# The attention's DMA queue in another order, and the zeroing of the feed-forward's slots moved into it

### Which function is being tuned?

```python
rel_pos = jnp.arange(L)[None, :] - jnp.arange(L)[:, None] + (MAX_LEN - 1)
rel_k = relative_k[rel_pos]
rel_v = relative_v[rel_pos]
scores = jnp.einsum('bhld,bhrd->bhlr', Q, K) * scale
scores = scores + jnp.einsum('bhld,lrd->bhlr', Q, rel_k)
attn = jax.nn.softmax(scores, axis=-1)
out = jnp.einsum('bhlr,bhrd->bhld', attn, V) + jnp.einsum('bhlr,lrd->bhld', attn, rel_v)
...
probs = softmax(xn @ router_w.T)          # the two largest are kept and renormalised
y = sum over experts of probs * (silu(g) * u) @ down_w      # g, u: gate and up products
return x + attention(xn) + y              # xn = layernorm(x)
```

### What was edited?

In each step SyncE now issues the store of unit k first, and only then waits for the store of unit k-1 and issues the load of that unit. For this, `rel_scratch` has four slots where it had two. The loads of the next head's keys come five units after those of its queries, with semaphores of their own. The zeros of `x_slots` are no longer written in `project`, 1248 rows of 1 KB at a time, but in the attention, 78 rows in every fourth unit; the tile of zeros is smaller and lives through both stages.

```diff
-CLEAR, CLEAR_P = SLOTS // NCH, 96
+CLEAR_STEP = 4
+CLEAR = SLOTS // (UNITS // CLEAR_STEP)
...
-        blank = sb("blank", [CLEAR_P, CLEAR // CLEAR_P * D])
...
-                sp.dma_start(hbm["x_slots"][bass.ds(g * CLEAR, CLEAR), :].rearrange("(p z) d -> p (z d)", p=CLEAR_P),
-                             blank[:, :]).then_inc(s_zero, 16)
...
-            nc.gpsimd.memset(blank[:, :], 0.0).then_inc(s_bl, 1)
+            nc.gpsimd.memset(keep["blank"][:, :], 0.0).then_inc(s_id, 1)
+            pool.wait_ge(s_id, 1)
...
             def step(it, k):
+                u = k
+                if exists(it, u):
+
+                    sp.wait_ge(s_ge, it * (2 * STEP) + 2 * u + 2)
+                    sp.nop(nofuse=True)
+                    if u >= 4:
+                        sp.wait_ge(s_gr[u % 4], uses(it, u - 4, 4, 16))
+                        sp.nop(nofuse=True)
+                    for to, a, w in rel_pieces(u % NB):
+                        sp.dma_start(hbm["rel_scratch"][u % 4, :, to:to + w], rel[u % 2][:, a:a + w]).then_inc(s_gw[u % 2], 16)
                 u = k - 1
                 if exists(it, u):
 
...
-                    sp.dma_start(skewed[u % 4][:, 0:w], skew_src(u % 2, w)).then_inc(s_gr[u % 4], 16)
-                u = k
-                if exists(it, u):
-
-                    sp.wait_ge(s_ge, it * (2 * STEP) + 2 * u + 2)
-                    sp.nop(nofuse=True)
-                    if u >= 2:
-                        sp.wait_ge(s_gr[(u - 2) % 4], uses(it, u - 2, 4, 16))
-                        sp.nop(nofuse=True)
-                    for to, a, w in rel_pieces(u % NB):
-                        sp.dma_start(hbm["rel_scratch"][u % 2, :, to:to + w], rel[u % 2][:, a:a + w]).then_inc(s_gw[u % 2], 16)
-                if LOAD0 <= k % NB < LOAD0 + 6 and exists(it, (k // NB + 1) * NB):
-
-                    head = k // NB + 1
-                    if head >= 2 and k % NB == LOAD0:
+                    sp.dma_start(skewed[u % 4][:, 0:w], skew_src(u % 4, w)).then_inc(s_gr[u % 4], 16)
+                if k % CLEAR_STEP == CLEAR_STEP - 1 and exists(it, k):
+
+                    rows = bass.ds((it * (STEP // CLEAR_STEP) + k // CLEAR_STEP) * CLEAR, CLEAR)
+                    sp.dma_start(hbm["x_slots"][rows, :], keep["blank"][:, :]).then_inc(s_zero, 16)
+                if LOAD0 <= k % NB and exists(it, (k // NB + 1) * NB):
+
+                    head, j = k // NB + 1, k % NB - LOAD0
+                    if head >= 2 and j == 0:
...
-                    load_stacks(sp, it, head, [k % NB - LOAD0])
-                    if k % NB == LOAD0:
+                    if j < 6:
+                        load_queries(sp, it, head, [j])
+                    if j >= 5:
+                        load_keys(sp, it, head, [j - 5])
+                    if j == 0:
...
             pipeline(sp, step)
+            sp.wait_ge(s_zero, 16 * (UNITS // CLEAR_STEP))
...
-        hbm["rel_scratch"] = nc.dram_tensor("rel_scratch", (2, P, RELW), FP32, kind="Internal").ap()
+        hbm["rel_scratch"] = nc.dram_tensor("rel_scratch", (4, P, RELW), FP32, kind="Internal").ap()
```

More of the change, by code:

```diff
@@ L128 @@
 SLOTS = GROUPS * GROUP
-CLEAR, CLEAR_P = SLOTS // NCH, 96
+CLEAR_STEP = 4
+CLEAR = SLOTS // (UNITS // CLEAR_STEP)
 CAP = TOK // GROUP
 PAD_T, PAD_E = NT // 2, NE // 2
-assert SLOTS % NCH == 0 and CLEAR % CLEAR_P == 0
+assert CLEAR * (UNITS // CLEAR_STEP) == SLOTS and CLEAR <= P
 GROUP_ORDER = (0, 2, 1, 3)
@@ L248, in project @@
         s_xc = sem("a_xc")
-        s_bl = sem("a_blank")
-        s_zero = sem("a_slots_cleared")
         s_xw = [sem(f"a_x_stored{i}") for i in range(2)]
@@ L317, in step @@
                                  table_parts[:, :, :]).then_inc(s_tbw, 16)
-                if first and par == 0:
-                    sp.wait_ge(s_bl, 1)
-                    sp.nop(nofuse=True)
-                sp.dma_start(hbm["x_slots"][bass.ds(g * CLEAR, CLEAR), :].rearrange("(p z) d -> p (z d)", p=CLEAR_P),
-                             blank[:, :]).then_inc(s_zero, 16)
                 for v, (kind, half) in enumerate(FULL):
@@ L354, in _ @@
             chunks(sp, step)
-            sp.wait_ge(s_zero, 16 * NCH)
-            sp.nop(nofuse=True)
             sp.wait_ge(s_rkd, 2 * 16 * len(K_PLANES))
@@ L383, in _ @@
                 if j:
-                    pool.wait_ge(s_id, j + 1)
+                    pool.wait_ge(s_id, j + 2)
                 nc.gpsimd.affine_select(out=pick[:, :], in_=pick[:, :], compare_op=ALU.not_equal, fill=1.0,
@@ L389, in _ @@
                                     base=-DK * (SHIFTS - 1), pattern=[[DK, SHIFTS]], channel_multiplier=1).then_inc(s_id, 1)
-            pool.wait_ge(s_id, SHIFTS + 2)
+            pool.wait_ge(s_id, SHIFTS + 3)
             nc.gpsimd.affine_select(out=shift_mask[:, :], in_=shift_mask[:, :], compare_op=ALU.is_ge, fill=0.0,
@@ L510, in _ @@
         def _(pe):
-            pe.wait_ge(s_id, SHIFTS + 3)
+            pe.wait_ge(s_id, SHIFTS + 4)
             pe.wait_ge(s_w, 16 * weights)
@@ L602, in attend @@
         o_ps, s_ps = psum[6][:, 0:HALF_C * VW], psum[6][:, HALF_C * VW:HALF_C * (VW + DK)]
-        s_stk = [sem(f"b_stacks{i}") for i in range(2)]
+        s_qin = [sem(f"b_queries{i}") for i in range(2)]
+        s_kin = [sem(f"b_keys{i}") for i in range(2)]
         s_vi = [sem(f"b_v_in{i}") for i in range(2)]
@@ L621, in attend @@
         s_lo = sem("b_low")
+        s_zero = sem("b_slots_cleared")
         s_pre = sem("b_stack_rows_set")
@@ L694, in tile_rows, with load_queries @@
             return slice(tile * ROW_TILE, tile * ROW_TILE + n)
-        def load_stacks(sp, it, head, planes=range(6)):
+        def load_queries(sp, it, head, parts=range(6)):
             b = head % 2
-            for j in planes:
+            for j in parts:
                 s, tile = j % 3, j // 3
@@ L703, in load_stacks, with load_keys @@
                 sp.dma_start(q_stack[b][r0:r0 + DK, :],
-                             hbm["planes"][0, Q_PLANES[s], rows, b * L:(b + 1) * L]).then_inc(s_stk[b], 16)
+                             hbm["planes"][0, Q_PLANES[s], rows, b * L:(b + 1) * L]).then_inc(s_qin[b], 16)
+        def load_keys(sp, it, head, parts=range(6)):
+            b = head % 2
+            for j in parts:
+                s, tile = j % 3, j // 3
+                rows = bass.ds((it + head // 2) * DK, DK)
+                r0 = tile * ROW_TILE + DK * s
                 keys = hbm["planes"][1:1 + KINDS, K_PLANES[s], rows, b * L + tile * HALF_L:b * L + (tile + 1) * HALF_L]
-                sp.dma_start(k_stack[b][r0:r0 + DK, :, :], keys.rearrange("v d n -> d v n")).then_inc(s_stk[b], 16)
+                sp.dma_start(k_stack[b][r0:r0 + DK, :, :], keys.rearrange("v d n -> d v n")).then_inc(s_kin[b], 16)
         def load_v(sp, it, head):
@@ L712, in load_v @@
             sp.dma_start(v_in[b][:, :, :], src.rearrange("o p n d -> p (o n) d")).then_inc(s_vi[b], 16)
-        STK = 12 * 16
+        STK = 6 * 16
         def near_block(half, part, c, d, a, z):
@@ L747, in _ @@
             sp.nop(nofuse=True)
-            load_stacks(sp, 0, 0)
+            load_queries(sp, 0, 0)
+            load_keys(sp, 0, 0)
             load_v(sp, 0, 0)
             def step(it, k):
+                u = k
[7 more added lines that the diff above has]
+                        sp.dma_start(hbm["rel_scratch"][u % 4, :, to:to + w], rel[u % 2][:, a:a + w]).then_inc(s_gw[u % 2], 16)
                 u = k - 1
@@ L870, in rel_products @@
                 if c == 0:
-                    pe.wait_ge(s_stk[(k // NB) % 2], it * STK + (k // NB // 2 + 1) * STK)
+                    pe.wait_ge(s_qin[(k // NB) % 2], it * STK + (k // NB // 2 + 1) * STK)
                 for tile in range(2):
@@ L882, in score_banks @@
                 banks = (pair, pair + 2)
+                if c == 0 and pair == 0:
+                    pe.wait_ge(s_kin[b], it * STK + (k // NB // 2 + 1) * STK)
                 lists = [[seg for seg in segments(c) if seg[0] == bank] for bank in banks]
@@ L1809, in program @@
             keep["pick"] = sbi("pick_dim", [P, DK])
+            keep["blank"] = sbi("blank", [CLEAR, D])
             keep["shift_mask"] = sbi("shift_mask", [P, SHIFTS])
```

### What does the profiler show before the change?

One profiled execution on the slowest core, in us unless ns is written; L12 is line 12 of the kernel. 1 busy time (PEld: TensorE's weight loads), 2 busy tenths in 40 slices (PEclk: granted clock), 3 DMA queues, 4 the chain that ended last, 5 costly groups with the idle time before them and its releaser, 6 DMA issues. The chain is left out here.

```text
span 4000.5 us, 177840 instructions
## 1 busy us (share of the span) xinstructions
PE 3468.4 (87%) x65430; PEld 2705.7 (68%) x65430; DVE 2470.0 (62%) x7245; ACT 2646.1 (66%) x5852; POOL 2748.4 (69%) x3015
## 2 busy tenths in 40 slices
PE   7488989898989898989898989899989899799991
PEld 4266767676767676666676767677767677559990
DVE  6366667666667666656675666666667666544443
ACT  3277777777767776767676777777778777224440
POOL 0187878787878787878787888787888788550006
PEclk9689999999989999989898999998999999659995
DMA  8765656565656565656565656565666565542224
GB/s 270 239 200 171 192 176 193 178 186 179 187 174 191 175 193 170 188 170 188 169 194 163 188 179 193 175 193 181 187 184 191 176 186 175 186 166 65 65 62 134
DMA packets 345830, 703.29 MB, mean 176 GB/s; under 512 B 58009, under 2 KB 157186, under 8 KB 343826
## 3 DMA queue, kind: packets, MB, share of 16 engines
q1 hardware_dynamic: 338706, 673.92, 54.5%
q0 software_dynamic: 6144, 16.79, 1.3%
HBM read 343.02 MB, written 347.46 MB: 173 GB/s over the span
## 5 line engine op out<-in xcount | busy, mean ns | idle before, releaser
L839 POOL TENSOR_TENSOR pt_near<-pt_full,pt_near 128x512 f16<-128x512 f32 (+3 forms) x2176 | 2000.8, 948 | 633.1 <-DVE pt_near L1140 565.6
L1047 ACT ACTIVATE pt_full<-pb,exp_bias 128x512 f32<-128x512 f32 x2048 | 1312.6, 693 | 582.0 <-PE pb L931 545.6
L1120 DVE TENSOR_REDUCE part_max<-pb 128x1 f32<-128x512 f32 (+3 forms) x1376 | 771.8, 575 | 513.0 <-DMA skewed<-rel_scratch 317.9
L1116 DVE CUSTOM_DVE_ANT_0 near_sum<-pb,skewed 128x512 bf16<-128x512 f32 (+3 forms) x1216 | 676.2, 572 | 339.3 <-PE pb L889 304.4
L983 PE MATMUL pb<-pt_near,table_high 128*128 128x64 f16 (+6 forms) x18432 | 873.7, 190 | 1.6 <-DVE rel_out L1163 0.8
L983 PE MATMUL pb<-pt_near,table_low 128*128 128x64 f16 (+6 forms) x9216 | 857.7, 191 | 0.0
L983 PEld LDWEIGHTS pb<-pt_near,table_high 128*128 128x128 f16 x18432 | 829.7, 99 | 1.9 <-DVE rel_out L1163 0.9
L983 PEld LDWEIGHTS pb<-pt_near,table_low 128*128 128x128 f16 x9216 | 800.3, 99 | 0.2 <-issue 0.2
L923 PE MATMUL pb<-ident,skewed 128*128 128x128 f32 x3840 | 674.8, 296 | 109.4 <-issue 54.2
L1039 ACT COPY rel<-pb 128x384 f32<-128x384 f32 x1024 | 439.4, 485 | 285.7 <-DMA rel_scratch<-rel 239.3
L957 PEld LDWEIGHTS pb<-v_head,pt_near 128*128 128x128 f16 x13440 | 435.3, 97 | 201.2 <-issue 138.7
(11 more groups left out here) (182 smaller groups left out, 4046.4 us busy)
## 6 DMA issues: line engine op xcount, KB each, us to landing
skewed<-rel_scratch SPq DMA_DIRECT2D x256, 576.0 KB, 4.8
rel_scratch<-rel SPq DMA_DIRECT2D x416, 319.5 KB, 5.3
rel_scratch<-rel SPq DMA_DIRECT2D x320, 320.0 KB, 4.6
skewed<-rel_scratch SPq DMA_DIRECT2D x64, 512.0 KB, 4.5
skewed<-rel_scratch SPq DMA_DIRECT2D x64, 448.0 KB, 3.9
k_stack<-planes_scratch SPq DMA_DIRECT2D x192, 96.0 KB, 5.1
planes_scratch<-planes SPq DMA_DIRECT2D x64, 256.0 KB, 4.2
rel_scratch<-rel SPq DMA_DIRECT2D x64, 256.0 KB, 4.5
```

Source lines behind the costliest of these rows:

```text
L839: ins = nc.gpsimd.tensor_tensor(pt_piece(c, 1, a, z, near), pt_full[e][:, (a - 4 * g) * P:(z - 4 * g) * P], pt_piece(c, 0, a, z, near), AL ...
L1047: nc.scalar.activation(pt_full[e][:, :], x_ps[e % 2][:, :], ACT.Exp, bias=exp_bias[:, 0:1]).then_inc(s_exp, 1)
L1116: ins = nc.vector.tensor_tensor_reduce(out=near_sum[:, col:col + z - a], in0=src, in1=skewed[k % 4][:, col:col + z - a], scale=1.0, scalar ...
L1120: ins = nc.vector.tensor_reduce(best, src, axis=AX.X, op=ALU.max)
```

### How fast was the old version?

| what | value |
|---|---|
| median of 3 runs | 3974.83 us (3958.41 to 4023.03) |
| the profiled execution | 4002.26 us, span 4000.5 us |
| busy in the span: TensorE, GpSimd, ScalarE, VectorE | 3468.4, 2748.4, 2646.1, 2470.0 us |
| first and last wait of SyncE for a store of `rel` | 185.7 and 3393.8 us |
| granted TensorE clock, mean | 0.913 |

### What happened to the run time?

New time over old: 0.9435, so faster.

The changed kernel takes 3746.84 us (median of 4 runs, 3739.77 to 3753.11) against 3977.4 us before (4 runs, 3958.41 to 4023.03): a ratio of 0.9435, with a 95% interval of 0.9395 to 0.9474. The profiled executions have spans of 4000.5 and 3746.3 us, 254 us apart; that of before lies above its median, so the medians are 230 us apart.

A forecast was written before the change was run, and what follows sets the result against it. It took SyncE's queue loop to bound the slow units, and TensorE and GpSimd nearly the good ones. Slow units 235 us, good units 20 and projection 10 make 265: 3975 - 265 = 3710 us, range 3600 to 3850.

The forecast's parts named there:

- this loop: Attention, SyncE queue: store, wait for landing, load, next store bounds slow units; 7.5 us of a unit of 8.1.
- ScalarE's waits for a store and TensorE's for ScalarE: Attention: ScalarE waited for a store 174 times, TensorE for ScalarE's copy 147 times; 147 taken as the slow units.
- The store no longer stands behind a load: Attention, SyncE queue: the store goes out as soon as rel is there, no longer behind a load.
- some 1 us of slack: Attention: the load goes out about 2 us later, but VectorE wants it two steps on, leaving this slack.
- the feared other side: Attention: skewed lands too late, TensorE stalls, about 180 full-width good units cost 1.6 us more: 4265 us; slower 0.03.
- 147 slow units: Attention: these units go from 8.1 to 6.5 us, 147 x 1.6 = 235 us.
- the good ones: Attention: 365 good units, nearly bound by TensorE and GpSimd, give 0 to 0.3 us each, up to 110; 20 counted.
- its one slow unit: Attention: in one slow unit of 8.1 us TensorE was busy for 6.8 us at a mean clock of 0.79.
- the zeros moved out of the projection: Projection: eight stores of 1248 KB go, 4.3 us each, at most 34 us; 10 counted.
- the small stores of zeros fit into idle transfer time: Attention: the small stores of zeros, moved there, fit into idle transfer time; no cost counted.

### Why was the prediction right, and where its sum was not?

**The main cause: the order of the queue.** Before, SyncE issued a store, waited until it had landed, issued the load of that unit, and only then could issue the next store. It waited 1830.9 us for its own stores, and full-width units followed one another in 6.89 us. With the store issued first, the store of the unit before has landed by the time the queue comes to wait for it (it waited 1.1 us in all), and the units follow in 5.82 us. With the new order and four slots alone, added to the kernel before, the kernel took 3753.57 us (ratio 0.9413), the whole gain; with the new order, the moved loads and zeros and still two slots 3770.36 us (0.9454); with only the order put back into the changed kernel 3876.56 us (0.9745). With the rest equal, the order was worth 3.1% of the kernel before (four slots, moved loads and zeros), 4.1% (two slots, moved loads and zeros: 0.9865 to 0.9454) and 4.1% (four slots, nothing moved: 0.9821 to 0.9413). The prediction named this loop as the limit, and that held: 3746.84 us was measured, 3710 forecast, in a range of 3600 to 3850. The new order does two things at once, it takes the wait for the landing out of the loop and it puts the store ahead of the load, where it lands sooner; no run separates them.

**Where ScalarE and TensorE waited was a symptom.** The prediction read the loop from ScalarE's waits for a store and TensorE's for ScalarE. With four buffers of `rel` in the old order these waits vanish, but the kernel still took 3958.34 us (0.9931): from 185 to 3150 us, TensorE's 95.3 us of waits for ScalarE were gone, and its waits for VectorE had risen from 40.6 to 104.0 us. The queue was the limit, whichever engine showed it.

**The store no longer stands behind a load.** The prediction also said that the store would no longer stand behind a load, and that the load, now later, would still come in time for VectorE, with some 1 us of slack. This step held too: a store's two pieces landed in 2.6 and 3.1 us (4.6 and 5.3 before), and the load of `skewed`, now behind it, in 5.3 (4.8). The Trainium skill's page "DMA: Bandwidth & Descriptors", section "Queues, rings and completion order", says that SyncE's transfers share one row of rings, and that each of the transfer engines consumes the descriptors of its ring in order; these landing times agree. The load is later by that and by its place, but VectorE waited for it only 1.6 us in the row that had 316.2 before: the slack was there, and the feared other side, a load too late for VectorE and 4265 us, did not come about.

**The failed step: how the gain was split.** The sum counted 147 slow units, one for each wait of TensorE for ScalarE's copy, at 8.1 us that would come down to 6.5 (235 us), and 20 us, at most 110, for the good ones, which it took to be bound by TensorE, on one unit that had it busy for 6.2 of 6.5 us. Both terms were mis-sized, in opposite directions. A wait of TensorE for ScalarE doesn't make a unit of 8.1 us: only 69 of all units took over 7.4 us, their time over 6.5 us adds up to 139 us, and 65 us of that kind remain after, most of it at the boundary of the loop over 32 units; the slow units thus gave about 74 us of the 246 that the attention lost, and all the others 172. And the one good unit wasn't typical: another had TensorE busy for 5.64 of 6.77 us at full clock, so the good ones could come down by a microsecond too. What bounds them now is largely TensorE, busy for 5.77 of 5.77 us in one unit and for 2739 of 2966 us in the whole attention. Some of it was given back: the narrow first unit of a head, in which the old queue caught up (3.6 us from load to load), now takes 5.7. That these 246 us, in the profiled pair, are near the 255 counted is luck: the two errors cancel.

**What the gain consists of.** In the attention TensorE was busy for 2868 us before and 2739 after, with the same matmuls, and idle for 341 and 227 us (stretches of 3209 and 2966 us): 129 us of the 243 between them are work done faster, and the rest is waits. The granted clock was 0.94 in the mean of the attention and is 0.97 now. In some of the slow units it had been 0.68 to 0.79, where TensorE had waited 1.5 to 1.8 us in each unit for ScalarE's copy. Taking each microsecond at the lower of the clock's two levels (1.2 of 2.4 GHz) as half a microsecond lost, half of 12% of 3209 us less half of 6% of 2966 us makes some 100 us, an estimate by rounded clocks, good to some tens of us. The Trainium skill's page "TensorE: Matmul & The Clock Gate", section "What's actually happening", has the clock at 1.2 or 2.4 GHz, by how busy TensorE has lately been; means between half and full clock, and longer busy time for the same matmuls, agree with that. The prediction read a low clock from its one slow unit. It goes with some slow units but doesn't make them: two others, of 8.4 and 8.7 us, ran at a granted clock of 1.00.

**The projection and the zeros.** For the zeros moved out of the projection, the prediction counted 10 us, since TensorE was busy there for 22 of 25 us. The attention did start 11 us earlier, with TensorE's busy time in that stretch unchanged at 22.08 us. But "the small stores of zeros fit into idle transfer time" is not shown: with the zeros and key loads left where they were the attention was 8 us shorter, and the kernel took 3753.57 us, the same within its interval. Moving them bought nothing on top of the order.

**The parts don't add up.** In the old order, four slots alone gave 1.8% (3896.14 us) and the moved key loads and zeros alone 1.35% (3918.27 us); on top of the new order neither gives anything clear of the noise. A reading that fits, and that no run isolates: while the queue is the limit, whatever relieves its transfers shows; once it isn't, TensorE's own pace hides it. With the new order and two slots the units of full width did take longer (6.19 us against 5.82), but the narrower ones made up for it. That four slots help at all in the old order, where no wait for a free slot is listed, is not explained by any run here.

### What carries over to other kernels?

A queue that takes its work in order is an engine with a pace of its own: where a transfer waits for one just issued on the same queue, count issue, landing and issue again as a loop, and hold it against the unit's time. Issue first whatever depends on nothing in flight, and wait afterwards for the older transfer; adding buffers at the engine that shows the wait mostly moved the wait, here from ScalarE to VectorE. To size a gain, take the mean over many units and not one good and one bad example, and count what the next engine allows.

### What did the runs show of the hardware?

The same store piece of 320 KB landed in 2.6 us (median) when issued ahead of the load, which has 576 KB at full width, and in 4.6 us when issued behind it, with the transfer engines busy for 0.63 and 0.60 of the time. Unexpected was that four scratch slots in place of two, without any listed wait for a slot and with the order unchanged, made the kernel 1.8% faster (0.9763 to 0.988).
